# A relational graph layer and a binned FFN: unpadded edge lists in four blocks a direction, one-hots times codes by VectorE

**Profiler page.** One profiled execution on the slowest core, in us unless ns is written; L12 is line 12 of the kernel. 1 busy time (PEld: TensorE's weight loads), 2 busy tenths in 40 slices (PEclk: granted clock), 3 DMA queues, 4 the chain that ended last, 5 costly groups with the idle time before them and its releaser, 6 DMA issues.

```text
span 2826.7 us, 56172 instructions
## 1 busy us (share of the span) xinstructions
PE 2280.1 (81%) x10466; PEld 1003.3 (35%) x10467; DVE 1918.6 (68%) x5937; ACT 1331.5 (47%) x3423; POOL 1439.5 (51%) x1488
## 2 busy tenths in 40 slices
PE   2699998999898999889989998887776666676177
PEld 1344444444444444444444444443221111111043
DVE  8686446799677777777767777888775444544731
ACT  4567776677555555555555555555540000000232
POOL 0100000000676766666666665777777777777244
PEclk9999999999999999999999999999996676655579
DMA  8322222222787877797777786777779777777754
GB/s 284 115 93 90 89 89 78 78 89 79 236 249 242 248 240 249 236 231 242 234 219 239 237 215 171 207 206 221 207 207 220 227 224 229 221 204 194 214 172 146
DMA packets 225829, 542.07 MB, mean 192 GB/s; under 512 B 31813, under 2 KB 64581, under 8 KB 225730
## 3 DMA queue, kind: packets, MB, share of 16 engines
q0 software_dynamic: 118592, 387.95, 48.0%
q1 hardware_dynamic: 107138, 153.09, 15.6%
HBM read 441.41 MB, written 101.71 MB: 192 GB/s over the span
## 4 chain that ended last, share of the span: by engine, by line
PE 37%; DVE 17%; issue 14%; DMA 12%; POOL 9%; DVEq 8%; ACT 3%; ACTq 0%; POOLq 0%; SPq 0%
DMA gath<-table,gidx 10%; PE bank L656 8%; POOL gath L377 8%; PE bank L682 6%; PE bank L644 5%; PE bank L646 5%; PE bank L645 5%; PE bank L684 5%; DVEq L1034 4%; DVE ohc L1020 3%; DVE ohr L1019 3%; DVE oh L1028 2%; DVE work L891 2%; DMA gath<-ffn_rows,fgi 1%; ACT trow L476 1%
## 5 line engine op out<-in xcount | busy, mean ns | idle before, releaser
L377 POOL DMA_INDIRECT gath<-table,gidx x1404 | 1350.9, 962 | 1187.9 <-DVE gidx L1089 656.6
L682 PE MATMUL bank<-gath,oh 128*128 128x512 f16 x1404 | 598.3, 426 | 331.7 <-DMA gath<-table,gidx 204.1
L1038 DVE SCALAR_TENSOR_TENSOR acc<-bank,ex,acc 128x512 f32 x702 | 526.8, 750 | 452.5 <-PE bank L684 357.0
L684 PE MATMUL bank<-gath,oh 128*128 128x512 f16 x1404 | 604.8, 431 | 0.0
L644 PE MATMUL bank<-big 128*128 128x512 f16 x1360 | 520.2, 382 | 8.5 <-ACT bank L464 7.8
L645 PE MATMUL bank<-big 128*128 128x512 f16 x1360 | 519.3, 382 | 0.0
L646 PE MATMUL bank<-big 128*128 128x512 f16 x1360 | 519.2, 382 | 0.0
L656 PE MATMUL bank<-ohc,ohr 128*128 128x388 f16 (+3 forms) x2544 | 439.0, 317 | 32.4 <-ACT ohr L488 32.2
L476 ACT ACTIVATE trow<-bank 128x512 f16<-128x512 f32 x320 | 189.9, 593 | 507.7 <-PE bank L646 507.7
L682 PEld LDWEIGHTS bank<-gath,oh 128*128 128x128 f16 x1404 | 139.8, 100 | 785.9 <-issue 320.4
L1020 DVE TENSOR_SCALAR ohc<-iota_h,big 128x388 f16<-128x388 f16 (+3 forms) x1272 | 416.6, 329 | 0.0
(11 more groups left out here) (181 smaller groups left out, 1368.0 us busy)
## 6 DMA issues: line engine op xcount, KB each, us to landing
table<-trow SPq DMA_DIRECT2D x320, 256.0 KB, 2.2
gath<-table,gidx POOLq DMA_INDIRECT x1404, 3.8
big<-in_L_gnn_W_rel SPq DMA_DIRECT2D x16, 1024.0 KB, 5.4
wstage<-in_L_gnn_W_rel SPq DMA_DIRECT2D x60, 256.0 KB, 3.7
big<-in_L_ffn_W SPq DMA_DIRECT2D x8, 1024.0 KB, 5.6
ffn_rows<-acc SPq DMA_DIRECT2D x20, 256.0 KB, 2.1
ffn_rows<-trow SPq DMA_DIRECT2D x20, 256.0 KB, 2.0
gath<-in_x SPq DMA_DIRECT2D x19, 256.0 KB, 2.9
```

What stands on the lines that cost most here:

```text
L377: pool.indirect_dma_start(out=gath[:, v * 2 * D:(v + 1) * 2 * D], out_offset=None, in_=table[d].ap(), in_offset=bass.IndirectOffsetOnAxis( ...
L682: nc.tensor.matmul(ps, oh[:, v, :], gath[:, v * 2 * D:v * 2 * D + D], start=(v % GT == 0), stop=False)
L684: nc.tensor.matmul(ps, oh[:, v, :], gath[:, v * 2 * D + D:(v + 1) * 2 * D], start=False, stop=(v % GT == GT - 1)).then_inc(agg, 1)
L1038: V.scalar_tensor_tensor(out=tile, in0=ag[v // GT % 3][:, :], scalar=agg_scale, in1=tile, op0=ALU.mult, op1=ALU.add).then_inc(agg_read, 1)
```

**Old kernel.**

| | before |
|---|---|
| median of 3 runs | 2829.02 us |
| profiled execution | 2828.62 us, span 2826.7 us |
| PE busy | 2280.1 us (81%), 10466 matmuls |
| DVE busy | 1918.6 us (68%), 5937 instructions |
| ACT busy | 1331.5 us (47%), 3423 instructions |
| POOL busy | 1439.5 us (51%), 1488 instructions |
| gathers | 1404, 962 ns each on POOL |
| data moved | 542.07 MB, 192 GB/s |

**Reference program.**

```python
h = layernorm(x)
H = einsum('rod,nd->rno', W_rel, h) + b_rel[:, None, :]      # 16 matrices of 512 x 512
agg = segment_sum(H[rel, tails], heads, 2500) + segment_sum(H[rel + 8, heads], tails, 2500)
x = x + relu(h @ W_self.T + b_self + agg)
y = layernorm(x)                                             # FFN: a row's first feature picks 1 of 8 bins
x = x + sum over k of (bin(y[:, 0]) == k) * (y @ W_ffn[k])   # 8 matrices of 512 x 512
```

**Modification.** Lists are not padded: a direction's 626 columns fall into 4 blocks (156, 156, 156 and 158 columns), 313 gathered pairs of tiles. Since a node tile may start anywhere in a pair, a table has one entry for each meeting of a node tile and a pair: a block has its pairs + 19 entries, a direction 389. For each entry VectorE loads tile and place from the table (2 values), makes the one-hots of two gathered tiles with one instruction (256 wide), loads the accumulator's place and adds; TensorE loads the pair's place in the ring and the number of the pair (2 values) and makes 4 matmuls. SyncE follows the gathers and, by another table, tells GpSimd which pair's place is free.

The codes multiply the column one-hots, so that both code parts stand side by side in one moving operand, and a column takes one matmul of 312 to 316 wide instead of two of 314 to 388. One VectorE instruction makes the one-hots of 4 columns (`tensor_tensor` on float16), and two more the products; ScalarE makes none. Counting moves from the layernorm phase into the projections. ScalarE issues the table's stores and the weight loads, which SyncE did. Most loops are unrolled: a slot is one projected tile (320 slots, in which 389 entries are summed in the second 160), and after that one entry (389 slots).

```diff
+NB = 4
+COLS = ((0, 156), (156, 156), (312, 156), (468, 158))
+PAIRS = [n // 2 for _, n in COLS]
+ENTRIES = [q + NT - 1 for q in PAIRS]
+CG = 4
+TILES = R * NT
+GROUP_SLOTS = [(46, 80), (160, 32), (196, 32), (232, 32), (272, 40), (324, 48), (390, 60), (470, 60)]
...
@@ gpsimd
-                pool.wait_ge(agg, t + GT)
-                for e in range(t, t + GT):
+                if i >= RING:
+                    pool.wait_ge(freed, i - RING + 1)
+                for t in range(2 * i, 2 * i + 2):
...
@@ scalar
-                    nc.scalar.activation(ohr[:, s, 1, :], ohr[:, s, 0, :], ACT.Copy, scale=e_lo[d][:, bass.ds(f, 1)])
-                    last = nc.scalar.activation(ohr[:, s, 0, :], ohr[:, s, 0, :], ACT.Copy,
-                                                scale=e_hi[d][:, bass.ds(f, 1)])
+            def store_rows(t):
+                u = t % STEPS
+                d, row = divmod(t * P, VROWS)
+                act.wait_ge(proj_read, t + 3)
+                act.dma_start(table[d].ap()[row:row + P, :], trow[:, u, :]).then_inc(row_out[u], 16)
...
@@ tensor
-                    for h in range(2):
-                        mm = nc.tensor.matmul(pm[h][:, 0:win], ohr[:, s, h, :], ohc[:, s, 0:win], start=False,
-                                              stop=False, skip_group_check=True)
+                    mm = nc.tensor.matmul(pm[:, 0:2 * wide], ohr[:, g % 2, v, :], mov[:, g % 2, v, 0:2 * wide],
+                                          start=(i == 0 and v == 0), stop=(CG * i + v == wide - 1),
+                                          skip_group_check=True)
...
+            def sum_entry(e):
+                pe.wait_ge(oh_ready, e + 1)
+                pe.wait_ge(agg_read, e + 1)
+                pe.nop(nofuse=True)
+                blk = entry_block(e)
+                at = row_at[32 * (blk % NB):32 * (blk % NB) + 1, e - entry_base(blk), 0:2]
+                _, (rows_at, pairs) = nc.values_load_multi_w_load_instructions(
+                    at, engines=[mybir.EngineType.PE], min_val=0, max_val=(RING - 1) * 4 * D)
+                pe.wait_ge(arrived, pairs)
+                ps = ag[e % 3][:, :]
+                for v in range(2):
+                    for h in range(2):
+                        mm = nc.tensor.matmul(ps, oh[:, e % HOTS, v * P:(v + 1) * P],
+                                              gath[:, bass.ds(rows_at + (2 * v + h) * D, D)],
+                                              start=(v == 0 and h == 0), stop=(v == 1 and h == 1))
+                mm.then_inc(agg, 1)
...
@@ vector
-                for v in range(cols[u]):
-                    s = (u % 2) * 5 + v
-                    f = perm_column(perm, n, u, v)
-                    V.tensor_scalar(ohr[:, s, 0, :], iota_h[:, 0:P], e_row[d][:, bass.ds(f, 1)], None, ALU.is_equal)
-                    last = V.tensor_scalar(ohc[:, s, 0:win], iota_h[:, 0:win], e_col[d][:, bass.ds(f, 1)], None,
-                                           ALU.is_equal)
+                V.tensor_tensor(by_twos(ohr[:, g % 2, 0:n, :].rearrange("p n c -> p (n c)"), n),
+                                iota_h[:, 0:P].rearrange("p (n a s) -> p n a s", n=1, s=2).broadcast_to([P, n, P // 2, 2]),
+                                paired(e_row[d][:, 2 * f:2 * (f + n)], n, P), ALU.is_equal)
...
+                for h, code in enumerate((e_hi[d], e_lo[d])):
+                    last = V.tensor_tensor(mov[:, g % 2, 0:n, h * wide:(h + 1) * wide].rearrange(
+                        "p n (a s) -> p n a s", s=2), hot, paired(code[:, 2 * f:2 * (f + n)], n, wide), ALU.mult)
...
+                at = hot_at[32 * (blk % NB):32 * (blk % NB) + 1, e - entry_base(blk), 0:2]
+                _, (tile, place) = nc.values_load_multi_w_load_instructions(
+                    at, engines=[mybir.EngineType.DVE], min_val=0, max_val=8 * PD - 4)
+                V.tensor_tensor(by_twos(oh[:, e % HOTS, :], 2),
+                                iota_n[:, bass.ds(tile, P)].rearrange("p (n a s) -> p n a s", n=1, s=2).broadcast_to(
+                                    [P, 2, P // 2, 2]),
+                                paired(loc[:, :, :].rearrange("p n s -> p (n s)")[:, bass.ds(place, 4)], 2, P),
+                                ALU.is_equal).then_inc(oh_ready, 1)
...
-                    j = dve.value_load(lbin[0:1, bass.ds(g, 1)], min_val=0, max_val=NT - 1)
+                place = dve.value_load(at, min_val=0, max_val=(NT - 1) * D)
...
+            for t in range(2 * TILES):
+                for blk, i in slot_groups(t + 1):
+                    hot_codes(blk, i)
+                sort_step(t)
+                row_low(t)
...
+                for e in slot_entries(t + 1):
+                    list_hots(e)
+                for e in slot_entries(t):
+                    add_entry(e)
```

More of the change, by code:

```diff
@@ L66 @@
 FAR = -20000.0
[L67 to L79, removed]
@@ new lines @@
+EQ = max(ENTRIES)
+assert EC * P == E and STEPS * ITS == NT and ECP >= EC and max(n for _, n in COLS) <= WIN
+assert N + K_BINS * (P - 1) < (FT + 1) * P
+ENTRY_FROM = TILES + 3
+LAST_SLOT = 2 * TILES + ED
+GROUP_SLOTS = [(46, 80), (160, 32), (196, 32), (232, 32), (272, 40), (324, 48), (390, 60), (470, 60)]
+TABLE_SLOTS = [154, 188, 222, 258, 306, 366, 444, 524]
+LIST_SLOTS = [157, 193, 229, 265, 314, 374, 452, 532]
+COUNT_SLOTS = (0, 88)
+RANK_SLOTS = (23, 44, 111)
+FFN_SLOT, FFN_EVERY = 2 * TILES + 215, 20
@@ new lines, in pair_base, with entry_base, entry_block, group_base @@
+def pair_base(blk):
+    return PD * (blk // NB) + sum(PAIRS[:blk % NB])
+def entry_base(blk):
+    return ED * (blk // NB) + sum(ENTRIES[:blk % NB])
+def entry_block(e):
+    return max(b for b in range(2 * NB) if entry_base(b) <= e)
+def group_base(blk):
+    return sum(GROUPS) * (blk // NB) + sum(GROUPS[:blk % NB])
+def slot_entries(t):
+    if t >= 2 * TILES:
+        return range(ED + t - 2 * TILES, min(ED + t - 2 * TILES + 1, 2 * ED))
+    n = 2 * TILES - ENTRY_FROM
+    at = max(t - ENTRY_FROM, 0)
+    return range(ED * at // n, ED * max(t + 1 - ENTRY_FROM, 0) // n)
@@ new lines, in slot_groups, with group_columns, slot_chunk @@
+def slot_groups(t):
+    found = []
+    for blk, (first, n) in enumerate(GROUP_SLOTS):
+        if first <= t < first + n:
+            g, at = GROUPS[blk % NB], t - first
+            found += [(blk, i) for i in range(g * at // n, g * (at + 1) // n)]
+    return found
+def group_columns(blk, i):
+    c0, n = COLS[blk % NB]
+    return c0 + CG * i, min(CG, n - CG * i)
+def slot_chunk(t):
+    w, j = divmod(t, NT)
+    return DK * (w + 1) + j // STEPS if w < SELF and j % STEPS == 2 and j // STEPS < DK else None
@@ L91, in build, with self_tile @@
+def self_tile(t):
+    j, odd = divmod(t - 2 * TILES, 2)
+    return j if 0 <= j < NT and not odd else None
 def build(nc, x, src, dst, etype, w_self, b_self, w_rel, b_rel, w_ffn, out):
@@ L141, in build @@
[L141 removed]
+        e_hi = [code_hi0[:, :], big[:, c1:c1 + 2 * ECP]]
+        e_lo = [code_lo0[:, :], big[:, c1 + 2 * ECP:c1 + 4 * ECP]]
+        e_row = [big[:, 32768:32768 + 2 * ECP], code_row1[:, :]]
+        e_col = [big[:, 32768 + 2 * ECP:32768 + 4 * ECP], big[:, c1 + 4 * ECP:c1 + 6 * ECP]]
         work = sb("work", [P, 2, WIN], F32)
[L143 to L144 removed]
@@ L159, in build @@
         ones = sb("ones", [P, P], F32)
+        ones_h = met_h[:, P + 2 * WIN:2 * P + 2 * WIN]
+        part = sb("part", [32, 1], F32)
         node1 = sb("node1", [P, NT], I32)
@@ L291, in store_rows @@
[L291 to L333, removed]
@@ L338, in load_x @@
+            for blk in range(2 * NB):
+                for i in range(PAIRS[blk % NB]):
+                    take_pair(pair_base(blk) + i)
+                    if i >= 2:
+                        give_back(blk, i - 2)
+                    elif blk:
+                        give_back(blk - 1, PAIRS[(blk - 1) % NB] - 2 + i)
+            sp.wait_ge(agg, 2 * ED)
             def load_x(j, u, n=P):
@@ new lines, in _ @@
+            act.wait_ge(banks_set, 1)
+            for t in range(2):
+                put_bias(t)
+            for t in range(2 * TILES):
+                row_high(t)
+                c = slot_chunk(t)
+                if c is not None:
+                    w_high(c // DK % 2, c, c % DK)
+                    if c + 1 < DK * NW:
+                        load_chunk(c + 1)
+                store_rows(t)
+                if t % NT == 4 and 1 <= t // NT:
+                    load_bias(t // NT + 1)
+                put_bias(t + 2)
@@ L534, in _ @@
+            for t in range(2 * TILES, LAST_SLOT):
+                j = self_tile(t)
+                if j is not None and j + 2 < NT:
+                    put_bias(2 * TILES + j + 2)
             for u in range(4):
                 act.wait_ge(row_out[u], 16 * (1 + 2 * R * ITS))
+            act.wait_ge(code_used, 2 * sum(GROUPS) + 2)
             for k in range(K_BINS):
+                if k == 0:
+                    act.wait_ge(proj_read, NT * NW + 2)
+                else:
```

(185 more changed lines are left out.)

716 lines of the change are left out of this document (270 added, 446 removed).

**Outcome.** The kernel after takes 3250.23 us (median of 4 runs, 3246.75 to 3260.25) against 2827.1 us before: 1.15 times as long, 95% interval 1.1471 to 1.153. The profiled execution has a span of 3245.0 us.

A forecast was written before the change was run, and what follows sets the result against it. Three stretches set the end: direction 0's projections on TensorE, projections beside gathers, then direction 1's gathers alone. 2829 - 70 - 40 - 35 = 2684 us; predicted 2685 us, 8 times in 10 between 2580 and 2810 us.

The forecast's parts named there:

- the price of a load: VectorE's table loads beside the sums: about 0.16 us for one load, read from idle time before 143 additions.
- The projections beside the sums: 160 tiles projected beside the first gathers: 6.1 us a tile instead of 6.35, saving 40 us.
- The second direction's sums: Last stretch, direction 1's gathers alone: fewer gathers save 97 us, VectorE's slots take some back; 35 us saved.
- The first stretch: Direction 0's projections on a full TensorE, up to about 710 us: fewer permutation columns and counting moved, 70 us less.
- The FFN's phase stays: The FFN's phase was claimed to stay as it was, with no term in the sum.
- ScalarE's lost products: Products taken from ScalarE were claimed not to be on the path; no saving counted.
- The strongest way to the other side: Second and third stretch: five loads an entry and slow 16-bit products make VectorE the limit, about 2900 us; slower: 0.15.
- Rivals: Other explanations in the experiments: slot order and 76 additional entries, SyncE's relay, constant addresses or even spread; no chances given.

**Why the prediction was wrong.**

The main cause: each of the 778 entries makes VectorE load three table values (two ahead of its one-hots, one ahead of its addition) and TensorE two before it can work, and such a load holds the engine's instruction stream for 0.5 us (one value: 0.316 + 0.183 us) to 1.0 us (two values). With the loads of both engines replaced by constants (so that sums land on other rows) the new kernel took 2514.43 us instead of 3250.23; with the loads put back and their values not used it took 3078.84 us. These 564 us alone are more than the 423 us by which the new kernel is slower than the old one.

- **Forecast: 2685 us, faster.** Measured 3250 us, slower by 15%. The direction was wrong.
- **The step that failed is the price of a load.** The prediction took 0.16 us for a load on VectorE, from 22.4 us of idle time before 143 additions of the old kernel, and its sum has nothing for TensorE's loads. The 0.16 us is what remained visible of a load that ran while the previous addition of 0.75 us was still at work, not what a load takes. The old load's instruction alone had a median of 0.305 us, to which register operations come. In the new kernel a load of two values takes 1.02 us until VectorE's one-hot starts, and the one-hot before it runs for only 0.29 us, so nearly all of it shows: in one slot of the projections the second one-hot came 0.99 us after the first had ended. TensorE's load of two values takes 0.92 us, and the old kernel had none in its sums.
- **The projections beside the sums: 6.1 us a tile forecast**, 160 x 0.25 = 40 us less than with the 6.35 us read from one stretch of the old kernel. Over all 160 tiles the old kernel took only (1714 - 732) / 160 = 6.1 us, so that base was too high. The new kernel took (1947 - 604) / 160 = 8.4 us. With both engines' loads out it took (1480 - 605) / 160 = 5.5 us, PE busy 388 of 400 us in one stretch: the work itself was even overestimated.
- **The second direction's sums: 35 us saved, by the forecast.** From the last projected tile to the last sum the old kernel took 2629 - 1714 = 915 us, the new one 3046 - 1947 = 1099 us, and without loads 2313 - 1480 = 833 us, 82 us less than the old. The terms given for the 35 us do not add up to it: 97 us for fewer gathers, less 170 slots at 3 us of VectorE where gathers ask 2.05, would be 64 us lost. Without loads VectorE was busy only 603 of the 833 us, and a gather came every 833 / 626 = 1.33 us: there the gathers' pace alone gave nearly the whole time.
- **The first stretch: 70 us forecast, 128 us measured** (first sum at 604 instead of 732 us). Right in direction, too small. The forecast's reasons were fewer permutation products and counting moved into the projections; no run shows what each is worth.
- **The FFN's phase stays**: 198 us after the last sum's matmul before, 199 us after. ScalarE's lost products were not on the path, as forecast: its busy time fell from 1331.5 to 593.8 us while the kernel became slower.
- **The strongest way to the other side** named the five loads, and 16-bit products at one element a cycle, and gave about 2900 us. The first half was the cause; the second did not occur. Making the one-hots and products of four columns took about 1.7 us: 512 elements took 418 ns and 624 took 478 ns, 112 elements more in 60 ns. The Trainium skill, "VectorE: DVE Perf Modes", section "The perf-mode tier table", has tensor_tensor on 16-bit data in SBUF (its column is bf16; here it is float16) at twice the rate of one element a cycle; the trace agrees (by an estimate from the page's 0.96 GHz, 112 elements would take 117 ns one by one). Its time was summed too low as well: at its own 7.2 us a tile and 2.7 us an entry the stretches come to (732 - 70) + 160 x 7.2 + 389 x 2.7 + 198 = 3062 us. Measured were 8.4 us a tile and 1099 / 389 = 2.8 us an entry. So the forecast had named the mechanism, but its main sum left TensorE's loads out and priced VectorE's too low.
- **Why neither engine is full.** By the order of the program, VectorE's loads delay one-hots and additions, TensorE starts its own load only when its waits are over, and its banks come free after VectorE's next load; this chain is argued, not measured apart. Leaving out VectorE's loads alone brought 526 us, TensorE's alone 105 us, both 736 us. So TensorE's loads cost 210 us where VectorE has none and 105 us where it has: half of that is hidden behind VectorE's. Placing the loads ahead of the waits brought only 51 us, so the price is mainly the time that a load holds its engine's instruction stream, not the place.
- **Rivals.** GpSimd's wait of 906.2 us for ring places that SyncE gives back looked like a cause; with VectorE's loads alone out and the relay untouched it was 366.4 us, and 121.4 us with both engines' loads out. The order of slots, the unrolled loops and the 76 more entries stayed in that last run, which was 11% faster than the old kernel. And the old kernel, with a load of two values on each of the two engines for each of its 702 pairs, went from 2827.27 to 3438.29 us.
- **The clock went along.** Between 1000 and 1400 us the mean granted clock was 1.00 of the higher level (2.4 GHz) in the old kernel, 0.87 in the new one, whose TensorE had gaps before its entries and ran part of the stretch at the lower level (1.2 GHz), and 1.00 again without the loads. The entries' matmuls had a mean of 463 ns in that stretch of the new kernel and 382 ns without loads. No run shows how many of the lost microseconds are the clock's.
- **Open:** of the 736 us, 171 us came with constant addresses and not with the loads themselves. Register operations ahead of the instructions (at most some 140 us, by an estimate from their medians: 36 us on TensorE, 104 us on VectorE) and the even spread of the constants are both possible; no run tells them apart.

**What to carry to other kernels.**

Price a table-driven loop by the queue's own records of a load and its register operations, not by the idle time that one well-hidden load leaves, and add that up for each engine that loads. Unpadding saved 152 gathers of 1404 but bought 778 x 5 loaded values where there had been 702; a load of two values for 0.3 us of work is dear, and a load of one value behind 0.75 us of running work shows only some 0.2 us. Before trusting a wait for a relay or a ring as a cause, take away what feeds it and see whether the wait stays.

**What was not expected of the hardware.**

- A load of two values from an on-chip table took a median of 534 ns on VectorE and 537 ns on TensorE, a load of one 316 ns on VectorE, and the register operations for each value another 183 ns (VectorE) or 151 ns (TensorE): together more than half of the load's own time. The Trainium skill, "Runtime: NRT & Kernel Launch", section "Instruction fetch mechanics", puts a load at about 200 ns a register, and speaks of loads from HBM, which no run here shows. In these loads from SBUF the second value added 534 - 316 = 218 ns, close to that figure, but the first cost 316 ns, and the operations behind a load come on top.
- Two such loads for each pair, one on either engine, made the old kernel 611 us slower. Even where its gathers had set the pace (POOL busy 230.2 of 300 us, and most of the rest its issue), they added 1184 - 915 = 269 us for 351 pairs, 0.77 us a pair.
- An address taken from a register cost TensorE nothing visible between matmuls that follow each other at the full clock: the four matmuls of an entry took 1.03 us with it and without it, though each has a register operation of 0.046 us.
